# Expert slots that carry x1 with its root, shift, probability and row number, and an expert stage that scatters x2 itself

## Chip, cores and metric

One core of a Trainium2 chip. The metric is the time on the device in microseconds; of the kernel before, the median of three runs is 4792.92 us (4785.94 to 4794.37).

## The reference, cut to what matters

Two layers on N = 20000 nodes of width D = 256. Only the end of the first layer and the start of the second are touched. Eight experts take at most C = 3125 rows each; a row that finds its expert full keeps x1.

```python
x1 = x + gnn(layernorm(x)) + mix(layernorm(x))
h = layernorm(x1)
probs = softmax(h @ gate_w + gate_b)
idx = argmax(probs); prb = probs[idx]
pos = (cumsum(one_hot(idx)) * one_hot(idx)).sum(-1) - 1
kept = pos < C
buf[idx, pos] = h                     # kept rows only
y = relu(buf @ w1 + b1) @ w2 + b2     # one expert at a time
x2 = x1 + nan_to_num(y[idx, pos] * prb * kept, nan=0, posinf=1e4, neginf=-1e4)
xn = layernorm(x2)                    # and on to the second layer
```

## The kernel before

The kernel is a row of stages with a barrier of all engines between them. `update_and_gate` goes through 40 groups of 512 rows, makes x1, stores it, normalises it, picks the expert of each row and scatters the normalised rows to their places in `slots` by indirect DMA. `expert_layers` goes through 56 blocks of 448 slots (seven for each expert; four experts' weights are held at a time, and the blocks take turns among the four). A block that lies beyond its expert's count skips its matmuls, but not the work of the other engines. It writes its rows to `y`. `combine_and_project` takes the 40 groups again: it gathers each row's y, weighs it by the probability, replaces what is not finite, adds x1, stores x2, normalises it and projects it. Each engine has a fixed order of work within a stage, and semaphores tie the engines together.

Of the kernel before, what the change touches and what calls it, by code (L numbers as in the profile page):

```python
# [25 lines left out]
P = 128  # L26
# [30 lines left out]
BLANK = (EXPERTS * MB + 1) * MT * J * D // P // BLANKS  # L57
assert BLANK * BLANKS * P == (EXPERTS * MB + 1) * MT * J * D and BLANKS < G
# [249 lines left out]
class HeadGram:  # L308
# [3 lines left out]
    def __init__(self, c, nc, T, C):  # L312
# [7 lines left out]
        self.blank = sb(c, nc, "h_blank", [P, BLANK])  # L320
        self.s_blank = sem(c, nc, "h_s_blank")
        self.gram = sb(c, nc, "h_gram", [P, KC, P + 1])
# [71 lines left out]
    def scalar_step(self, act, g, b, u, k, more):  # L394
        self.mark(act, g * EU + k)
        if k == 0 and g < BLANKS:
            act.dma_start(self.T["slots"].rearrange("r d -> (r d)").rearrange("(p n) -> p n", p=P)
                          [:, g * BLANK:g * BLANK + BLANK], self.blank[:, :]).then_inc(self.s_blank, 16)
# [36 lines left out]
    def vector_begin(self, v):  # L435
        v.memset(self.zero[:, :], 0.0)
        v.memset(self.blank[:, :], 0.0)
# [838 lines left out]
def update_and_gate(nc, T, C):  # L1276


    NX, NA, N1, NL, B = 4, 6, 5, 4, 2
    BJ = B * J  # L1280
    assert G % B == 0
    with Stage(nc) as c:
# [3 lines left out]
        x1_t = sb(c, nc, "b_x1", [P, N1, J, D])  # L1286
        xl_t = sb(c, nc, "b_xl", [P, NL, J, D])
# [7 lines left out]
        sd = sb(c, nc, "b_sd", [P, 2, BJ])  # L1295
        rs = sb(c, nc, "b_rs", [P, 2, BJ])
        nb = sb(c, nc, "b_nb", [P, 2, BJ])
# [15 lines left out]
        sent = [sem(c, nc, f"b_sent{b}") for b in range(NL)]  # L1313
# [13 lines left out]
        s_sd = sem(c, nc, "b_s_sd")  # L1327
        s_rs = sem(c, nc, "b_s_rs")
        s_xl = sem(c, nc, "b_s_xl")
# [8 lines left out]
        def _(sp):  # L1338
# [21 lines left out]
        def _(pool):  # L1360
# [26 lines left out]
            for b in range(NL):  # L1387
                pool.wait_ge(sent[b], 16 * J * len(range(b, G, NL)))
# [53 lines left out]
        def _(act):  # L1442
# [33 lines left out]
        def _(v):  # L1476
# [8 lines left out]
            def update(g):  # L1485
# [4 lines left out]
                after(v, s_xl, g - N1 + 1)  # L1490
                for h in range(2):
                    v.wait_ge(s_mm, g * J + 2 * h + 2)
                    v.tensor_tensor(x1[:, 2 * h:2 * h + 2, :], px[h][:, :, 0:D], x_t[:, g % NX, 2 * h:2 * h + 2, :], ALU.add)
# [4 lines left out]
                for j in range(J):  # L1498
                    i = v.scalar_tensor_tensor(x1[:, j, :], ag[:, j, 0:D], inv[:, j:j + 1], x1[:, j, :], ALU.mult, ALU.add)
                i.then_inc(s_x1, 1)  # L1500
                v.wait_ge(s_x1, g + 1)
                for j in range(J):
                    i = v.bn_stats(stats[:, j, :], x1[:, j, :])
# [18 lines left out]
            def choose(n):  # L1522
# [7 lines left out]
                step.then(v.tensor_tensor(lg[:, :, :], lg[:, :, :], over(pos), ALU.subtract))  # L1530
                v.tensor_copy(C["gap"][:, at, :], lg[:, :, :])
# [10 lines left out]
            def places(n):  # L1542
                at = slice(n * BJ, n * BJ + BJ)
                for g in (n * B - 2 * B, n * B - 2 * B + 1):
                    if g >= 0:
                        v.wait_ge(sent[g % NL], 16 * J * (g // NL) + 16 * J)
# [11 lines left out]
                v.tensor_copy(C["kept"][:, at], kept)  # L1558
                step.then(v.tensor_scalar(far, kept, -FAR, FAR, ALU.mult, ALU.add))
                v.tensor_tensor(C["from"][:, at], slot, kept, ALU.mult)  # L1560
# [25 lines left out]
def expert_layers(nc, T, C, beside):  # L1586

    SETS, FC, R = 4, FF // P, MT  # L1590
    NX, NW = 4, J * MT
    total = EXPERTS * MB
    per = SETS * MB
    with Stage(nc) as c:
        xe = sb(c, nc, "m_xe", [R, NX, J, D])
# [6 lines left out]
        yt = sb(c, nc, "m_yt", [R, 2, J, D])  # L1602
# [5 lines left out]
        y_out = [sem(c, nc, f"m_y_out{b}") for b in range(2)]  # L1608
        names = ("go", "pt", "xt", "h", "even", "odd", "y", "yt", "beside", "read")
# [8 lines left out]
        def slot_rows(dram, n):  # L1618
            e, _, w = place(n)
            a = (e * MB + w) * NW  # L1620
            return dram[a:a + NW, :].rearrange("(p j) d -> p j d", j=J)
# [10 lines left out]
        def _(sp):  # L1632
            def load(n):
                after(sp, S["pt"], n - NX + 1)
                sp.dma_start(xe[:, n % NX], slot_rows(T["slots"], n)).then_inc(x_in[n % NX], 16)

            for n in range(NX):
                load(n)
            for n in range(total):
                if n + NX < total:  # L1640
                    load(n + NX)
                sp.wait_ge(S["yt"], n + 1)
                sp.dma_start(slot_rows(T["y"], n), yt[:, n % 2]).then_inc(y_out[n % 2], 16)
            for b in range(2):
                sp.wait_ge(y_out[b], 16 * (total // 2))

        @block.gpsimd
        def _(pool):
            for e in range(SETS):
                load_weights(pool, e)  # L1650
            beside(pool, S["beside"], 0, 1)
            for e in range(SETS, EXPERTS):
                last = per - SETS + e % SETS
                pool.wait_ge(S["y"], last + 1)
                pool.wait_ge(S["yt"], last + 1)
                load_weights(pool, e)
            pool.wait_ge(S["beside"], 16 * (ET + 1))

        @block.tensor
        def _(pe):  # L1660
            def turn(n):
                pe.wait_ge(x_in[n % NX], 16 * (n // NX) + 16)
                after(pe, S["xt"], n)
                for k in range(KC):
                    for j in range(J):
                        i = pe.transpose(pxt[:, k, j * R:(j + 1) * R], xe[:, n % NX, j, k * P:(k + 1) * P], C["ident"][0:R, 0:R])
# [17 lines left out]
            def second(n, tokens):  # L1684
                e, k, w = place(n)
                b = n % 2
                after(pe, S["yt"], n - 1)
# [32 lines left out]
        def _(act):  # L1720
            for n in range(total + 1):
                if n < total:
                    act.wait_ge(S["pt"], n + 1)
                    if n > 0:
                        act.wait_ge(S["h"], n * FC)
                    act.copy(xt[:, :, :], pxt[:, :, 0:NW]).then_inc(S["xt"], 1)  # L1726
                if n < total:
                    after(act, S["y"], n - 1)
                    for f in range(0, FC, 2):
                        act.wait_ge(S["h"], n * FC + f + 1)  # L1730
                        act.activation(ht[:, n % 2, f, :], ph[f % 2][:, 0:NW], ACT.Relu, bias=b1[:, place(n)[1], f:f + 1])\  # L1731
                            .then_inc(S["even"], 1)

        @block.vector
        def _(v):
            for t in (*ph, *py):
# [3 lines left out]
            def output(n):  # L1740
                v.wait_ge(S["y"], n + 1)
                after(v, y_out[n % 2], 16 * (n // 2))
                v.tensor_tensor(yt[:, n % 2], py[n % 2][0:R, :, :], b2[0:R, place(n)[1], :].unsqueeze(1).to_broadcast([R, J, D]),  # L1743
                                ALU.add).then_inc(S["yt"], 1)

            for n in range(total):
                after(v, S["y"], n - 1)
                for f in range(1, FC, 2):
                    v.wait_ge(S["h"], n * FC + f + 1)
                    v.tensor_scalar(ht[:, n % 2, f, :], ph[f % 2][:, 0:NW], b1[:, place(n)[1], f:f + 1], 0.0, ALU.add, ALU.max)\  # L1750
                        .then_inc(S["odd"], 1)
                if n > 0:
                    output(n - 1)
            output(total - 1)
# [3 lines left out]
def combine_and_project(nc, T, C):  # L1758


    NX, NY, NL, NH = 5, 6, 4, 3
    with Stage(nc) as c:
        x1_t = sb(c, nc, "d_x1", [P, NX, J, D])
        yg_t = sb(c, nc, "d_yg", [P, NY, J, D])
        xl_t = sb(c, nc, "d_xl", [P, NL, J, D])
        hp_t = sb(c, nc, "d_hp", [P, NH, J, EW])
        fin = sb(c, nc, "d_fin", [P, J, D], I32)
        sg = sb(c, nc, "d_sg", [P, J, D])
        neg = sb(c, nc, "d_neg", [P, J, D])
# [10 lines left out]
        gap = C["gap"]  # L1780
# [10 lines left out]
        got = [sem(c, nc, f"d_got{b}") for b in range(NY)]  # L1791
        x2o = [sem(c, nc, f"d_x2o{b}") for b in range(NX)]
# [3 lines left out]
        names = ("par", "aw", "wh", "ex", "wt", "z", "x2", "rs", "xl", "pt", "tr", "mm", "hp", "mq", "qe", "qt", "step")  # L1796
# [851 lines left out]
```

## Time and profile before

| what | before |
|---|---|
| the profiled execution, us | 4779.54 |
| its span, us | 4777.6 |
| PE busy over the span | 3426.2 us, 72% |
| DVE busy over the span | 2903.3 us, 61% |
| POOL busy over the span | 1958.8 us, 41% |
| first scatter to slots (L1375) | 707.4 us |
| last scatter to slots | 1077.9 us |
| first load of slots (L1635) | 1088.0 us |
| last output of the expert stage (L1743) | 1952.71 us |
| combine, 1960 to 2340: replacing what is not finite, mean ns of each on DVE (L1984 to L1987) | 687, 802, 679, 1225 |
| the same stretch: DVE L1988 and L1990 (adding x1), mean ns | 1352, 1226 |
| the same stretch: ACT weighing y (L1917), mean ns of one of four in a group | 520 |
| a full block in the expert stage, on PE: first product (L1677), second (L1693) | 13.82 us, 13.98 us |
| expert stage, one relu on DVE (L1750, four in a block), mean ns | 680 |
| update, 760 to 1040: gathers and scatters on POOL, mean ns | 970, 998 |

Times are microseconds of one profiled execution. PE is TensorE's matmuls, PEld its weight loads, DVE VectorE, ACT ScalarE, POOL GpSimd and SP SyncE; L1743 is line 1743 of the kernel. PEq is PE's sequencer. "Idle before" is the time that an engine waited ahead of a group, and the arrow names what ended that wait.

### The profile page before, as it was taken

The numbers are of one execution on the slowest core, as the hardware profiler recorded it, in microseconds if no ns is written. First come the engines' busy times: TensorE is split into PE (matmuls) and PEld (weight loads), VectorE is DVE, ScalarE is ACT, GpSimd is POOL, SyncE is SP. The second block draws the span as 40 slices with busy tenths as digits, with TensorE's granted clock in tenths as the row PEclk, the third lists the DMA queues.
The fourth block names the chain that finished last, engine by engine and source line by source line (L and its number), as shares of the span: only waits on it lengthen the run. The fifth ranks groups of instructions, "written<-read, shape, count | busy, mean of one in ns | idle before, by whom it ended". The sixth has DMA issues, their size and how long they took to land. (4 is left out here: it accounts for less than half of the span.)

```text
span 4777.6 us, 51441 instructions
## 1 busy us (share of the span) xinstructions
PE 3426.2 (72%) x14805; PEld 2537.6 (53%) x14805; DVE 2903.3 (61%) x8282; ACT 1559.5 (33%) x3628; POOL 1958.8 (41%) x1953
## 2 busy tenths in 40 slices
PE   6867656657988999687759985977662000699998
PEld 5655535544665666444437774866551000656666
DVE  7889948861133122499958996758776998800001
ACT  2268833331122122377743331323332000022221
POOL 0066647777750000377747630027542442022221
PEclk9977768878999999899979997989996555599999
DMA  7889868743135122488957754768885887021110
GB/s 245 289 301 321 295 177 271 245 158 110 36 90 157 36 63 63 141 284 278 274 183 235 230 169 166 245 215 301 294 279 206 283 282 234 10 74 59 59 53 29
DMA packets 302140, 888.49 MB, mean 186 GB/s; under 512 B 64870, under 2 KB 113355, under 8 KB 296737
## 3 DMA queue, kind: packets, MB, share of 16 engines
q1 hardware_dynamic: 203200, 637.69, 38.9%
q0 software_dynamic: 93184, 221.17, 16.5%
q10 hardware_dynamic: 5472, 26.15, 1.3%
q8 instruction: 143, 2.34, 0.2%
q14 instruction: 141, 1.15, 0.1%
HBM read 452.11 MB, written 442.68 MB: 187 GB/s over the span
## 5 line engine op out<-in xcount | busy, mean ns | idle before, releaser
L1693 PE MATMUL m_py<-m_w,m_ht 128*112 128x256 f32 x1856 | 405.4, 379 | 0.0
L1677 PE MATMUL m_ph<-m_xt,m_w 128*128 128x448 f32 x928 | 367.4, 555 | 36.4 <-ACT m_xt L1726 28.1
L979 POOL DMA_INDIRECT e_msg<-t_z,k_lane_i x235 | 245.2, 1043 | 335.3 <-POOLq L92 227.0
L1848 POOL DMA_INDIRECT d_yg<-t_y,k_from x160 | 168.5, 1053 | 502.8 <-POOLq L92 454.1
L1693 PEld LDWEIGHTS m_py<-m_w,m_ht 128*112 128x112 f32 x1856 | 326.1, 177 | 69.9
L2509 DVE TENSOR_TENSOR n_yt<-n_py,n_b 128x1024 f32<-128x1024 f32 x20 | 24.5, 1225 | 530.5 <-PE n_py L2474 530.5
L1731 ACT ACTIVATE m_ht<-m_ph,m_b 128x448 f32<-128x448 f32 x224 | 133.2, 635 | 642.4 <-PE m_ph L1677 418.7
L1750 DVE TENSOR_SCALAR m_ht<-m_ph,m_b 128x448 f32<-128x448 f32 x224 | 145.5, 680 | 296.6 <-PE m_ph L1677 294.8
L2296 PE MATMUL s_pc<-s_cnt,k_ones 128*128 128x7 f32 (+1 forms) x26 | 7.7, 368 | 437.1 <-DVE s_cnt L2318 400.8
L1100 POOL DMA_INDIRECT e_msg<-t_hp,k_src_pos x235 | 243.3, 1035 | 136.3 <-DVE e_run L1222 71.3
L1743 DVE TENSOR_TENSOR m_yt<-m_py,m_b 112x1024 f32<-112x1024 f32 x56 | 68.3, 1220 | 376.7 <-PE m_py L1693 375.5
L1677 PEld LDWEIGHTS m_ph<-m_xt,m_w 128*128 128x128 f32 x928 | 179.8, 196 | 210.3 <-issue 165.8
L2465 PE MATMUL n_ph<-n_xt,n_w 128*128 128x512 f32 x640 | 279.9, 596 | 2.4 <-ACT n_xt L2495 2.4
L2474 PE MATMUL n_py<-n_w,n_ht 128*128 128x256 f32 x1280 | 279.4, 379 | 0.0
L1100 POOL DMA_INDIRECT e_msg<-t_hp,k_lane_i x235 | 230.6, 981 | 107.7 <-issue 66.2
L2474 PEld LDWEIGHTS n_py<-n_w,n_ht 128*128 128x128 f32 x1280 | 241.8, 190 | 32.6 <-issue 0.5
L1901 PE MATMUL d_php<-d_wh,d_tr 128*128 128x264 f32 x640 | 191.5, 423 | 88.9 <-ACT d_tr L1938 88.8
L1581 POOL DMA_INDIRECT k_src_pos<-t_last,k_lane_i x236 | 223.3, 946 | 77.9 <-issue 77.9
L2438 POOL DMA_INDIRECT out<-n_yt,k_row_i x80 | 79.0, 987 | 412.7 <-DVE n_yt L2511 394.4
L2089 PE MATMUL f_php<-f_wh,f_tr 128*128 128x258 f32 x940 | 245.5, 384 | 0.0
L2499 ACT ACTIVATE n_ht<-n_ph,n_b 128x512 f32<-128x512 f32 x160 | 110.0, 688 | 410.2 <-PE n_ph L2465 410.2
L2296 PEld LDWEIGHTS s_pc<-s_cnt,k_ones 128*128 128x128 f32 x26 | 6.5, 310 | 438.3 <-DVE s_cnt L2318 400.9
(405 smaller groups left out, 8965.2 us busy)
## 6 DMA issues: line engine op xcount, KB each, us to landing
t_sums<-e_run SPq DMA_DIRECT2D x94, 660.0 KB, 3.9
t_sel<-g_row SPq DMA_DIRECT2D x40, 1026.0 KB
f_s<-t_sums SPq DMA_DIRECT2D x47, 660.0 KB
t_hp<-f_hp SPq DMA_DIRECT2D x47, 645.0 KB, 3.3
t_sums<-e_run SPq DMA_DIRECT2D x47, 645.0 KB, 5.6
t_slots<-h_blank ACTq DMA_DIRECT2D x38, 672.0 KB
m_xe<-t_slots SPq DMA_DIRECT2D x56, 448.0 KB, 5.0
t_y<-m_yt SPq DMA_DIRECT2D x56, 448.0 KB
```

Of the source, the lines that this page charges most:

```text
L979: pool.indirect_dma_start(msg[:, i % NM, :], None, table, bass.IndirectOffsetOnAxis(ap=C["lane_i"][:, i, 0:1], axis=0)).then_inc(g_in[i % ...
L1100: pool.indirect_dma_start(msg[:, i % NM, :], None, T[table], bass.IndirectOffsetOnAxis(ap=index(i), axis=0))\
L1581: pool.indirect_dma_start(C["src_pos"][:, i:i + 1], None, T["last"], bass.IndirectOffsetOnAxis(ap=node, axis=0))\
L1677: i = pe.matmul(ph[f % 2][:, 0:NW], w1[:, k, c_, f * P:(f + 1) * P], xt[:, c_, :], start=(c_ == 0), stop=(c_ == KC - 1))
L1693: i = pe.matmul(py[b][0:R, j, :], ht[:, b, f, j * R:(j + 1) * R], w2[:, k, f, :], start=(f == 0), stop=(f == FC - 1))
L1731: act.activation(ht[:, n % 2, f, :], ph[f % 2][:, 0:NW], ACT.Relu, bias=b1[:, place(n)[1], f:f + 1])\
L1750: v.tensor_scalar(ht[:, n % 2, f, :], ph[f % 2][:, 0:NW], b1[:, place(n)[1], f:f + 1], 0.0, ALU.add, ALU.max)\
L1848: pool.indirect_dma_start(yg_t[:, g % NY, j, :], None, T["y"], bass.IndirectOffsetOnAxis(ap=C["from"][:, g * J + j:g * J + j + 1], axis=0))\
L1901: o = pe.matmul(php[i % 4][:, 0:EW], tr_t[:, i // J % 2, k, i % J * P:(i % J + 1) * P], wh[:, k, :], start=(k == 0), stop=(k == KC - 1))
L2089: o = pe.matmul(php[i % 4][:, 0:EW2], tr_t[:, i % 2, k, :], wh[:, k, :], start=(k == 0), stop=(k == KC - 1))
L2465: i = pe.matmul(ph[f % 2][:, :], w1[:, k, f * P:(f + 1) * P], xt[:, k, :], start=(k == 0), stop=(k == KC - 1))
L2474: i = pe.matmul(py[n % 2][:, j, :], ht[:, n % 2, f, j * P:(j + 1) * P], w2[:, f, :], start=(f == 0), stop=(f == FC - 1))
```

## The change

The row that is scattered to a slot is x1 itself with four numbers behind it (RW = D + 4): the reciprocal root, the shift, the probability and the row number. The update stage stores x1 as the first content of x2. The root is worked out on DVE with `inverse_root` (ten small operations), and the softmax of the winner in this stage too. The expert stage normalises each block on ACT, weighs the result, replaces what is not finite, adds x1 and scatters the rows to x2 with four indirect DMAs a block; the weights are loaded on SyncE's queue. The combine stage loads x2 and keeps its normalisation and projections. The tensors x1 and y are gone. `end` holds the six DVE operations that `combine` held. Unused slots get a row number out of bounds.

```diff
...
+RW = D + 4
+BLANK = (EXPERTS * MB + 1) * J // BLANKS
+assert BLANK * BLANKS == (EXPERTS * MB + 1) * J and BLANKS < G
...
-                sp.dma_start(rows(T["x1"], g), x1_t[:, g % N1]).then_inc(outs[g % N1], 16)
+                sp.dma_start(rows(T["x2"], g), x1_t[:, g % N1, :, 0:D]).then_inc(outs[g % N1], 16)
...
             def scatter(g):
                 pool.wait_ge(s_io, g // B + 1)
-                pool.wait_ge(s_xl, g + 1)
                 for j in range(J):
                     a = g % B * J + j
                     pool.indirect_dma_start(T["slots"], bass.IndirectOffsetOnAxis(ap=io[:, g // B % 2, a:a + 1], axis=0),
-                                            xl_t[:, g % NL, j, :], None, bounds_check=top, oob_is_err=False)\
-                        .then_inc(sent[g % NL], 16)
+                                            x1_t[:, g % N1, j, :], None, bounds_check=top, oob_is_err=False)\
+                        .then_inc(sent[g % N1], 16)
...
-            def norm(g):
-                n, a = g // B, g % B * J
-                act.wait_ge(s_rs, n + 1)
-                after(act, sent[g % NL], 16 * J * (g // NL))
-                for j in range(J):
-                    o = act.activation(xl_t[:, g % NL, j, :], x1_t[:, g % N1, j, :], ACT.Identity,
-                                       bias=nb[:, n % 2, a + j:a + j + 1], scale=rs[:, n % 2, a + j:a + j + 1])
-                o.then_inc(s_xl, 1)
+            def chances(n):
+                act.wait_ge(s_gap, n + 1)
+                act.activation(ex[:, :, :], lg[:, :, :], ACT.Exp).then_inc(s_ex, 1)
 
             turned(0)
             for n in range(G // B):
                 turned(n * B + 1)
                 if n > 0:
-                    norm(n * B - 2)
+                    chances(n - 1)
                 if n * B + 2 < G:
                     turned(n * B + 2)
-                if n > 0:
-                    norm(n * B - 1)
-                act.wait_ge(s_ve, n * B + 2)
-                act.activation(sd[:, n % 2], ve[:, n % 2], ACT.Sqrt).then_inc(s_sd, 1)
-            for g in range(G - 2, G):
-                norm(g)
+            chances(G // B - 1)
...
-                after(v, s_xl, g - N1 + 1)
+                after(v, sent[g % N1], 16 * J * (g // N1))
...
+            def tail(n, k):
+                b = n * B % N1
+                return x1_t[:, b:b + B, :, D + k]
+
+            def pairs(a):
+                return a.rearrange("p (a j) -> p a j", a=B)
+
             def scales(n):
-                v.wait_ge(s_sd, n + 1)
-                after(v, s_xl, (n - 1) * B)
-                step.then(v.reciprocal(rs[:, n % 2], sd[:, n % 2]))
-                v.scalar_tensor_tensor(nb[:, n % 2], mv[:, :, 0], -1.0, rs[:, n % 2], ALU.mult, ALU.mult).then_inc(s_rs, 1)
+                v.wait_ge(s_ve, n * B + 2)
+                inverse_root(v, step, rs[:, n % 2], ve[:, n % 2], nt)
+                v.scalar_tensor_tensor(tail(n, 1), pairs(mv[:, :, 0]), -1.0, pairs(rs[:, n % 2]), ALU.mult, ALU.mult)
+                v.tensor_copy(tail(n, 0), pairs(rs[:, n % 2]))
+                v.tensor_copy(tail(n, 3).bitcast(I32), pairs(C["ids"][:, n * BJ:n * BJ + BJ]))
...
+                v.wait_ge(s_ex, n + 1)
+                step.then(v.tensor_reduce(far, ex[:, :, :], AX.X, ALU.add))
+                step.then(v.reciprocal(tail(n, 2), pairs(far)))
...
-    NX, NW = 4, J * MT
+    NX, NY, NW = 6, 4, J * MT
...
         def _(sp):
             def load(n):
-                after(sp, S["pt"], n - NX + 1)
-                sp.dma_start(xe[:, n % NX], slot_rows(T["slots"], n)).then_inc(x_in[n % NX], 16)
-
-            for n in range(NX):
+                after(sp, S["end"], n - NX + 1)
+                sp.dma_start(xe[:, n % NX], slot_rows(n)).then_inc(x_in[n % NX], 16)
+
+            for n in range(2):
                 load(n)
-            for n in range(total):
-                if n + NX < total:
-                    load(n + NX)
-                sp.wait_ge(S["yt"], n + 1)
-                sp.dma_start(slot_rows(T["y"], n), yt[:, n % 2]).then_inc(y_out[n % 2], 16)
-            for b in range(2):
-                sp.wait_ge(y_out[b], 16 * (total // 2))
+            for e in range(SETS):
+                load_weights(sp, e)
+            for n in range(2, total):
+                load(n)
+                old = n - 3
+                if per - SETS <= old < per:
+                    sp.wait_ge(S["sum"], old + 1)
+                    load_weights(sp, SETS + old % SETS)
 
         @block.gpsimd
         def _(pool):
-            for e in range(SETS):
-                load_weights(pool, e)
-            beside(pool, S["beside"], 0, 1)
-            for e in range(SETS, EXPERTS):
-                last = per - SETS + e % SETS
-                pool.wait_ge(S["y"], last + 1)
-                pool.wait_ge(S["yt"], last + 1)
-                load_weights(pool, e)
+            top = pool.to_reg(NP - 1)
+            for n in range(total):
+                if n < total - 8:
+                    beside(pool, S["beside"], n, total - 8)
+                pool.wait_ge(S["end"], n + 1)
+                for j in range(J):
+                    pool.indirect_dma_start(T["x2"], bass.IndirectOffsetOnAxis(ap=io[:, n % NY, j:j + 1], axis=0),
+                                            yt[:, n % NY, j, :], None, bounds_check=top, oob_is_err=False).then_inc(y_out[n % NY], 16)
             pool.wait_ge(S["beside"], 16 * (ET + 1))
+            for b in range(NY):
+                pool.wait_ge(y_out[b], 16 * J * len(range(b, total, NY)))
...
             def turn(n):
-                pe.wait_ge(x_in[n % NX], 16 * (n // NX) + 16)
+                pe.wait_ge(S["xl"], n + 1)
                 after(pe, S["xt"], n)
                 for k in range(KC):
                     for j in range(J):
-                        i = pe.transpose(pxt[:, k, j * R:(j + 1) * R], xe[:, n % NX, j, k * P:(k + 1) * P], C["ident"][0:R, 0:R])
+                        i = pe.transpose(pxt[:, k, j * R:(j + 1) * R], xl[:, n % 2, j, k * P:(k + 1) * P], C["ident"][0:R, 0:R])
...
-            for n in range(total + 1):
-                if n < total:
-                    act.wait_ge(S["pt"], n + 1)
-                    if n > 0:
-                        act.wait_ge(S["h"], n * FC)
-                    act.copy(xt[:, :, :], pxt[:, :, 0:NW]).then_inc(S["xt"], 1)
-                if n < total:
-                    after(act, S["y"], n - 1)
-                    for f in range(0, FC, 2):
-                        act.wait_ge(S["h"], n * FC + f + 1)
-                        act.activation(ht[:, n % 2, f, :], ph[f % 2][:, 0:NW], ACT.Relu, bias=b1[:, place(n)[1], f:f + 1])\
-                            .then_inc(S["even"], 1)
+            def norm(n):
+                act.wait_ge(x_in[n % NX], 16 * (n // NX) + 16)
+                after(act, S["pt"], n - 1)
+                for j in range(J):
+                    x = xe[:, n % NX, j, :]
+                    i = act.activation(xl[:, n % 2, j, :], x[:, 0:D], ACT.Identity, bias=x[:, D + 1:D + 2], scale=x[:, D:D + 1])
+                i.then_inc(S["xl"], 1)
+
+            def weigh(n):
+                act.wait_ge(S["sum"], n + 1)
+                for j in range(J):
+                    i = act.mul(yt[:, n % NY, j, :], yt[:, n % NY, j, :], xe[:, n % NX, j, D + 2:D + 3])
+                i.then_inc(S["z"], 1)
+
+            norm(0)
+            norm(1)
+            for n in range(total):
+                act.wait_ge(S["pt"], n + 1)
+                after(act, S["h"], n * FC)
+                act.copy(xt[:, :, :], pxt[:, :, 0:NW]).then_inc(S["xt"], 1)
+                if n + 2 < total:
+                    norm(n + 2)
+                after(act, S["y"], n - 1)
+                for f in range(0, FC, 2):
+                    act.wait_ge(S["h"], n * FC + f + 1)
+                    act.activation(ht[:, n % 2, f, :], ph[f % 2][:, 0:NW], ACT.Relu, bias=b1[:, place(n)[1], f:f + 1])\
+                        .then_inc(S["even"], 1)
+                if n > 1:
+                    weigh(n - 2)
+            weigh(total - 2)
+            weigh(total - 1)
...
-            def output(n):
+            def add_up(n):
                 v.wait_ge(S["y"], n + 1)
-                after(v, y_out[n % 2], 16 * (n // 2))
-                v.tensor_tensor(yt[:, n % 2], py[n % 2][0:R, :, :], b2[0:R, place(n)[1], :].unsqueeze(1).to_broadcast([R, J, D]),
-                                ALU.add).then_inc(S["yt"], 1)
+                after(v, y_out[n % NY], 16 * J * (n // NY))
+                v.tensor_copy(io[:, n % NY, :], xe[:, n % NX, :, RW - 1].bitcast(I32))
+                v.tensor_tensor(yt[:, n % NY], py[n % 2][0:R, :, :], b2[0:R, place(n)[1], :].unsqueeze(1).to_broadcast([R, J, D]),
+                                ALU.add).then_inc(S["sum"], 1)
+
+            def end(n):
+                y = yt[:, n % NY]
+                v.wait_ge(S["z"], n + 1)
+                after(v, S["end"], n)
+                v.tensor_scalar(neg[:, :, :], y, 0.0, -1.0e4, ALU.is_lt, ALU.mult)
+                v.tensor_scalar(sg[:, :, :], y, 0.0, 1.0e4, ALU.is_gt, ALU.mult)
+                step.then(v.tensor_scalar(fin[:, :, :], y, 0.0, 0.0, ALU.mult, ALU.is_equal))
+                step.then(v.tensor_tensor(sg[:, :, :], sg[:, :, :], neg[:, :, :], ALU.add))
+                step.then(v.copy_predicated(sg[:, :, :], fin[:, :, :], y))
+                v.tensor_tensor(y, xe[:, n % NX, :, 0:D], sg[:, :, :], ALU.add).then_inc(S["end"], 1)
 
             for n in range(total):
                 after(v, S["y"], n - 1)
                     v.wait_ge(S["h"], n * FC + f + 1)
                     v.tensor_scalar(ht[:, n % 2, f, :], ph[f % 2][:, 0:NW], b1[:, place(n)[1], f:f + 1], 0.0, ALU.add, ALU.max)\
                         .then_inc(S["odd"], 1)
+                if n > 1:
+                    end(n - 2)
                 if n > 0:
-                    output(n - 1)
-            output(total - 1)
+                    add_up(n - 1)
+            add_up(total - 1)
+            end(total - 2)
+            end(total - 1)
...
-            def gather(g):
-                after(pool, S["x2"], g - NY + 1)
-                for j in range(J):
-                    pool.indirect_dma_start(yg_t[:, g % NY, j, :], None, T["y"],
-                                            bass.IndirectOffsetOnAxis(ap=C["from"][:, g * J + j:g * J + j + 1], axis=0))\
-                        .then_inc(got[g % NY], 16)
...
-            def scale(g):
-                act.wait_ge(got[g % NY], 16 * J * (g // NY) + 16 * J)
-                for j in range(J):
-                    o = act.mul(yg_t[:, g % NY, j], yg_t[:, g % NY, j], C["w"][:, g * J + j:g * J + j + 1])
-                o.then_inc(S["z"], 1)
...
-            def combine(g):
-                x, y = x1_t[:, g % NX], yg_t[:, g % NY]
-                v.wait_ge(S["z"], g + 1)
-                v.tensor_scalar(neg[:, :, :], y, 0.0, -1.0e4, ALU.is_lt, ALU.mult)
-                v.tensor_scalar(sg[:, :, :], y, 0.0, 1.0e4, ALU.is_gt, ALU.mult)
-                step.then(v.tensor_scalar(fin[:, :, :], y, 0.0, 0.0, ALU.mult, ALU.is_equal))
-                step.then(v.tensor_tensor(sg[:, :, :], sg[:, :, :], neg[:, :, :], ALU.add))
-                step.then(v.copy_predicated(sg[:, :, :], fin[:, :, :], y))
+
+            def statistics(g):
+                x = x_t[:, g % NX]
                 v.wait_ge(ins[g % NX], 16 * (g // NX) + 16)
-                v.tensor_tensor(x, x, sg[:, :, :], ALU.add).then_inc(S["x2"], 1)
-                v.wait_ge(S["x2"], g + 1)
...
```

## Rows read from the trace of the kernel before

**Rows 1.** Busy time in stretches of the update, expert and combine stages.
```profile
core 0: us, PE busy (x) PEld busy (x) DVE busy (x) ACT busy (x) POOL busy (x), PEclk, DMA share, GB/s
740.00:860.00 120.00, 80.31 (x343) 63.00 (x341) 101.63 (x438) 43.16 (x110) 91.63 (x94) 0.83 0.80 266
...
1500.00:1900.00 400.00, 384.73 (x1527) 261.82 (x1526) 86.92 (x115) 75.25 (x115) 5.39 (x8) 0.99 0.22 68
...
2160.00:2340.00 180.00, 144.00 (x511) 86.38 (x512) 170.66 (x433) 131.59 (x319) 141.12 (x128) 0.99 0.86 281
```

**Rows 2.** Groups of instructions by shape, 1960 to 2340: busy, mean ns, idle before.
```profile
L1931 ACT ACTIVATE d_xl<-d_x,d_nb,d_rs 128x256 f32<-128x256 f32 x124 | 64.4, 590 | 56.7 <-DVE d_nb L2008 56.7
...
L1988 DVE COPY_PREDICATED d_sg<-d_fin,d_yg 128x1024 f32<-128x1024 int32 x31 | 41.9, 1352 | 1.1
```

**Rows 3.** Timeline of the expert stage: outputs on DVE, start and length.
```profile
1378.52 1.22 DVE L1743 TENSOR_TENSOR m_yt<-m_py,m_b 112x1024 f32<-112x1024 f32 x1
...
1416.44 1.22 DVE L1743 TENSOR_TENSOR m_yt<-m_py,m_b 112x1024 f32<-112x1024 f32 x1
```

**Rows 4.** Chain that ended last: the last stage's weights, start and length.
```profile
4177.22 11.68 DMA n_b<-in_ffn_b
```

More of the change, by code:

```diff
@@ L319, in __init__ @@
         self.zero = sb(c, nc, "h_zero", [P, 512])
-        self.blank = sb(c, nc, "h_blank", [P, BLANK])
+        self.blank = sb(c, nc, "h_blank", [MT, BLANK, RW])
+        self.none = sb(c, nc, "h_none", [MT, BLANK])
         self.s_blank = sem(c, nc, "h_s_blank")
+        self.s_far0 = sem(c, nc, "h_s_far0")
         self.gram = sb(c, nc, "h_gram", [P, KC, P + 1])
@@ L436, in vector_begin @@
         v.memset(self.zero[:, :], 0.0)
-        v.memset(self.blank[:, :], 0.0)
+        v.memset(self.blank[:, :, 0:RW - 1], 0.0)
+        v.memset(self.none[:, :], FAR).then_inc(self.s_far0, 1)
+        v.wait_ge(self.s_far0, 1)
+        v.tensor_copy(self.blank[:, :, RW - 1].bitcast(I32), self.none[:, :])
         for b in range(2):
@@ L1276, in update_and_gate @@
 def update_and_gate(nc, T, C):
-    NX, NA, N1, NL, B = 4, 6, 5, 4, 2
+    NX, NA, N1, B = 4, 6, 8, 2
     BJ = B * J
-    assert G % B == 0
+    assert G % B == 0 and N1 % B == 0
     with Stage(nc) as c:
@@ L1312, in update_and_gate @@
         outs = [sem(c, nc, f"b_outs{b}") for b in range(N1)]
-        sent = [sem(c, nc, f"b_sent{b}") for b in range(NL)]
+        sent = [sem(c, nc, f"b_sent{b}") for b in range(N1)]
         got = [sem(c, nc, f"b_got{b}") for b in range(NA)]
@@ L1326, in update_and_gate @@
         s_ve = sem(c, nc, "b_s_ve")
-        s_sd = sem(c, nc, "b_s_sd")
-        s_rs = sem(c, nc, "b_s_rs")
-        s_xl = sem(c, nc, "b_s_xl")
+        s_gap = sem(c, nc, "b_s_gap")
+        s_ex = sem(c, nc, "b_s_ex")
         s_tot = sem(c, nc, "b_s_tot")
@@ L1386, in _ @@
                     scatter(g + a)
-            for b in range(NL):
-                pool.wait_ge(sent[b], 16 * J * len(range(b, G, NL)))
+            for b in range(N1):
+                pool.wait_ge(sent[b], 16 * J * len(range(b, G, N1)))
         @block.tensor
@@ L1502, in update @@
                 for j in range(J):
[L1503 removed]
+                    i = v.bn_stats(stats[:, j, :], x1[:, j, 0:D])
                 step.then(i)
@@ L1529, in choose @@
                 step.then(v.tensor_reduce(pos, lg[:, :, :], AX.X, ALU.max))
-                step.then(v.tensor_tensor(lg[:, :, :], lg[:, :, :], over(pos), ALU.subtract))
-                v.tensor_copy(C["gap"][:, at, :], lg[:, :, :])
+                v.tensor_tensor(lg[:, :, :], lg[:, :, :], over(pos), ALU.subtract).then_inc(s_gap, 1)
+                v.wait_ge(s_gap, n + 1)
                 step.then(v.scalar_tensor_tensor(rk[:, :, :], lg[:, :, :], 0.0, ev[:, 0, :].unsqueeze(1).to_broadcast(wide),
@@ L1594, in expert_layers @@
     with Stage(nc) as c:
-        xe = sb(c, nc, "m_xe", [R, NX, J, D])
+        xe = sb(c, nc, "m_xe", [R, NX, J, RW])
+        xl = sb(c, nc, "m_xl", [R, 2, J, D])
         w1 = sb(c, nc, "m_w1", [P, SETS, KC, FF])
@@ L1601, in expert_layers @@
         ht = sb(c, nc, "m_ht", [P, 2, FC, NW])
-        yt = sb(c, nc, "m_yt", [R, 2, J, D])
+        yt = sb(c, nc, "m_yt", [R, NY, J, D])
+        io = sb(c, nc, "m_io", [R, NY, J], I32)
+        fin = sb(c, nc, "m_fin", [R, J, D], I32)
+        sg = sb(c, nc, "m_sg", [R, J, D])
+        neg = sb(c, nc, "m_neg", [R, J, D])
         pxt = ps(c, nc, "m_pxt", [P, KC, 512])
@@ L1607, in expert_layers @@
         x_in = [sem(c, nc, f"m_x_in{b}") for b in range(NX)]
-        y_out = [sem(c, nc, f"m_y_out{b}") for b in range(2)]
-        names = ("go", "pt", "xt", "h", "even", "odd", "y", "yt", "beside", "read")
+        y_out = [sem(c, nc, f"m_y_out{b}") for b in range(NY)]
+        names = ("go", "xl", "pt", "xt", "h", "even", "odd", "y", "sum", "z", "end", "beside", "step")
         S = {n: sem(c, nc, "m_s_" + n) for n in names}
@@ L1686, in second @@
                 b = n % 2
-                after(pe, S["yt"], n - 1)
+                after(pe, S["sum"], n - 1)
                 with pe.If(w * NW < tokens[k]):
@@ L1779, in combine_and_project @@
         aa = sb(c, nc, "d_aa", [P, KC, 2 * GH])
-        gap = C["gap"]
         stats = sb(c, nc, "d_stats", [P, J, 6])
@@ L1808, in load @@
             def load(g):
-                after(sp, x2o[g % NX], 16 * (g // NX))
                 after(sp, S["xl"], g - NX + 1)
-                sp.dma_start(x1_t[:, g % NX], rows(T["x1"], g)).then_inc(ins[g % NX], 16)
+                sp.dma_start(x_t[:, g % NX], rows(T["x2"], g)).then_inc(ins[g % NX], 16)
             def store_xn(g):
@@ L1823, in _ @@
             for g in range(G + 3):
-                if g < G:
-                    sp.wait_ge(S["x2"], g + 1)
-                    sp.dma_start(rows(T["x2"], g), x1_t[:, g % NX]).then_inc(x2o[g % NX], 16)
                 if 1 <= g <= G:
@@ L1836, in _ @@
                         .then_inc(qo[(g - 3) % 2], 16)
-            for sems, n in ((x2o, NX), (xno, NL), (hpo, NH), (qo, 2)):
+            for sems, n in ((xno, NL), (hpo, NH), (qo, 2)):
                 for b in range(n):
@@ L1857, in scatter @@
                         .then_inc(sdo[g % NH], 16)
-            for g in range(NY):
-                gather(g)
             for g in range(G):
-                if g + NY < G:
-                    gather(g + NY)
-                if g > 0:
-                    scatter(g - 1)
-            scatter(G - 1)
+                scatter(g)
             for b in range(NH):
@@ L1910, in _ @@
         def _(act):
-            act.activation(gap[:, :, :], gap[:, :, :], ACT.Exp).then_inc(S["ex"], 1)
-            act.wait_ge(S["wt"], 1)
-            def scale(g):
-                act.wait_ge(got[g % NY], 16 * J * (g // NY) + 16 * J)
-                for j in range(J):
-                    o = act.mul(yg_t[:, g % NY, j], yg_t[:, g % NY, j], C["w"][:, g * J + j:g * J + j + 1])
-                o.then_inc(S["z"], 1)
             def query(g, n):
@@ L2010, in _ @@
             for g in range(G):
-                combine(g)
+                statistics(g)
                 scales(g)
@@ L2519, in scratch @@
         T[name] = nc.dram_tensor("t_" + name, shape, dt).ap()
-    for name in ("xn", "x1", "x2"):
+    for name in ("xn", "x2"):
         scratch(name, (NP, D))
@@ L2544, in build @@
             ("cut_prev", [P, ET], F32), ("cut_next", [P, ET], F32), ("fresh", [P, ET], F32),
-            ("carry_cut", [P, P], F32), ("carry_cut_t", [P, P], F32), ("inv_cnt", [P, NP // P], F32), ("gap", [P, NP // P, EXPERTS], F32), ("kept", [P, NP // P], F32),
-            ("from", [P, NP // P], I32), ("src_pos", [P, ET + 1], I32), ("sd2", [P, ET], F32), ("w", [P, NP // P], F32), ("wsel", [P, NP // P], F32), ("row_i", [P, 2, SCOLS], I32),
+            ("carry_cut", [P, P], F32), ("carry_cut_t", [P, P], F32), ("inv_cnt", [P, NP // P], F32),
+            ("src_pos", [P, ET + 1], I32), ("sd2", [P, ET], F32), ("wsel", [P, NP // P], F32), ("row_i", [P, 2, SCOLS], I32),
             ("tokens", [P, EXPERTS], I32),
```

51 lines of the change are left out of this document (16 added, 35 removed).

## The prediction

> Three stages change, with barriers between them, so each is priced by itself.
>
> Combine stage: VectorE is busy for 170.66 of 180 us [rows 1], about 11.9 us a group (380 us by 31 copies, [rows 2]). Six operations go, 5.97 us together by their means. Then TensorE sets the pace: its 144 of 180 us are 9.5 us a group, and ScalarE's wait of 1.8 us a group for the shift [rows 2] mostly goes. I estimate 10 us a group, 1.9 saved, 40 groups: -75 us, and -8 us for the gathers at its start.
>
> Expert stage: TensorE bounds it where blocks have rows, 384.73 of 400 us [rows 1]. A full block needs some 28 us of matmuls, and VectorE's extra 6 us hide in that. But many blocks are skipped, and between 1378.52 and 1416.44 [rows 3] a full block and three skipped ones take 37.9 us, so a skipped one costs about 3.3 us. Now VectorE owes each about 10.3 us (relu 2.7, adding 1.4, ending 6.0), and ScalarE normalises and weighs. Its order puts this ahead of the relus that the next full block needs. I estimate +8 us in each of five such rounds and +4 in five with two skipped: +60 us.
>
> Weights: the second set now shares SyncE's queue ahead of the slot load that ScalarE waits for before its relus. Such a load took 11.68 us [rows 4]; four of them, partly hidden, cost +40 us. The longer tail costs +10 us.
>
> Update stage: gathers and scatters stay 320, near 1.28 us each with the gap between them, and set the pace. VectorE, at 101.63 of 120 us [rows 1], gains about 0.85 us a group and comes level: +5 us.
>
> Sum: -83 + 60 + 40 + 10 + 5 = +32 us, shaded to +24 since the costs of order may overlap.
>
> The strongest way to the other side: the skipped blocks' work overlaps with the full blocks' matmuls after all, the weights arrive in time, and combine falls to TensorE's 9.5 us; then the kernel takes about 4735 us.
>
> I predict 4817 us, 8 times in 10 between 4750 and 4865. Chances: faster by over 0.2% 0.27, within 0.2% 0.10, slower by over 0.2% 0.63.

## The result and the profile after

The change makes the kernel slower: 4887.08 us (median of 4 runs) against 4793.65 us, a ratio of 1.0197 (95% interval 1.0179 to 1.0215), 93 us. The forecast was 4817 us, with a range of 4750 to 4865 us; the measured time lies above it.

Since a barrier stands between the stages, and the blocks of the expert stage can be told in both traces by their products, the two profiled executions (spans of 4777.6 and 4884.3 us, 106.7 us apart) can be laid side by side. The profiled execution of the kernel before, 4779.5 us, was about 14 us faster than the median of its runs, so the table adds up to some 13 us more than the medians differ by. A round is four blocks, one of each of the four experts whose weights are held.

| stretch | before, us | after, us | difference |
|---|---|---|---|
| up to the expert stage's first load of slots | 1088.0 | 1107.2 | +19.2 |
| to the first product of its second block | 35.4 | 48.9 | +13.5 |
| to the first product of the first round with skipped blocks (seven full blocks and two skipped ones) | 204.3 | 205.9 | +1.6 |
| four of the five rounds of one full and three skipped blocks | 149.4 | 182.4 | +33.0 |
| the change to the second set of weights, with the fifth such round | 71.5 | 136.0 | +64.5 |
| full blocks of the second set | 124.4 | 126.0 | +1.6 |
| four of the five rounds of two full and two skipped blocks | 238.7 | 260.3 | +21.6 |
| to the end of the last product | 55.6 | 60.1 | +4.5 |
| to the combine stage's first load | 11.3 | 40.0 | +28.7 |
| to its last projection | 476.0 | 393.7 | -82.3 |
| all the rest | 2323.1 | 2323.6 | +0.5 |

Busy time in stretches of the update, expert and combine stages after, which answer to [rows 1]:

```profile
core 0: us, PE busy (x) PEld busy (x) DVE busy (x) ACT busy (x) POOL busy (x), PEclk, DMA share, GB/s
740.00:860.00 120.00, 69.56 (x315) 56.00 (x314) 102.02 (x453) 18.34 (x53) 91.01 (x94) 0.76 0.77 253
...
1500.00:1900.00 400.00, 316.85 (x1168) 206.68 (x1168) 187.36 (x236) 132.24 (x252) 187.06 (x190) 0.89 0.20 58
...
2200.00:2360.00 160.00, 144.70 (x534) 89.20 (x535) 85.75 (x357) 111.18 (x267) 77.79 (x67) 1.00 0.66 223
```

In the combine stage TensorE is now busy for 144.70 of 160 us and VectorE for 85.75: the bound has gone over, as forecast. In the expert stage TensorE fell from 384.73 to 316.85 of 400 us; these are the same times and not the same blocks, as the change of weights falls in this stretch only after the change. The groups of the combine stage (2180 to 2560) show that the wait for the shift, 56.7 us in [rows 2], is gone; what is left is TensorE's wait of 37.4 us for ScalarE's copies:

```profile
L1926 PE MATMUL d_php<-d_wh,d_tr 128*128 128x264 f32 x637 | 181.2, 407 | 37.4 <-ACT d_tr L1954 37.3
...
L1947 ACT ACTIVATE d_xl<-d_x,d_nb,d_rs 128x256 f32<-128x256 f32 x158 | 83.3, 631 | 0.0
```

A round of one full and three skipped blocks, from one full block's first product to the next, took 37.4 us before and takes 45.6 us after. TensorE's first product of a full block, before and then after (start, length, and in brackets the wait ahead of it):

```profile
1401.98 13.82 PE L1677 MATMUL m_ph<-m_xt,m_w 128*128 128x448 f32 x32 [1.61 <-ACT m_xt L1726]
```

```profile
1407.39 15.04 PE L1690 MATMUL m_ph<-m_xt,m_w 128*128 128x448 f32 x32 [7.13 <-ACT m_xt L1753]
```

Besides the longer wait the product itself is 1.2 us longer: TensorE's granted clock in these two stretches was 0.89 of full before and 0.81 after.

The waits of the expert stage after (engine, line, what it waited for: us in total, times, longest):

```profile
ACT m_xl L1739 <- DMA m_xe<-t_slots: 120.1, 7, 28.9
...
PE m_ph L1690 <- ACT m_xt L1753: 67.2, 18, 8.0
PE m_ph L1690 <- ACT m_ht L1759: 63.2, 4, 18.3
```

Four waits of TensorE for a relu of ScalarE make 63.2 us, and none of them was there before. The timeline shows where one comes from:

```profile
1544.49 5.74 PE L1690 MATMUL m_ph<-m_xt,m_w 128*128 128x448 f32 x8 [6.65 <-ACT m_xt L1753]
...
1549.84 1.22 DVE L1777 TENSOR_TENSOR m_yt<-m_py,m_b 112x1024 f32<-112x1024 f32 x1
...
1551.09 0.40 SPq L1639 DMA_DIRECT2D m_w<-in_moe_w  x1
...
1553.14 0.44 SPq L1645 DMA_DIRECT2D m_xe<-t_slots  x1
...
1561.55 2.08 ACT L1739 ACTIVATE m_xl<-m_xe 112x256 f32<-112x256 f32 x4 [17.22 <-DMA m_xe<-t_slots]
1563.53 0.61 ACT L1759 ACTIVATE m_ht<-m_ph,m_b 128x448 f32<-128x448 f32 x1
1564.19 12.14 PE L1690 MATMUL m_ph<-m_xt,m_w 128*128 128x448 f32 x24 [13.96 <-ACT m_ht L1759]
```

Read it backwards. TensorE stops 13.96 us after a quarter of the block's first product, for a relu. ScalarE has been idle for 17.22 us ahead of that relu, because its order puts the normalisation of the block two further on first, and those slots are not there. SyncE issued their load only at 1553.14: it had waited for VectorE's addition at 1549.84 and then issued four loads of weights. The load then took 8.4 us to land, where the median of all such loads is 3.6 us.

At the start of the stage the issuing itself is long. SyncE issues the sixteen loads of the first four sets of weights from 1108.07 to 1129.82 us, 21.8 us, and only then the third block's slots, which ScalarE could normalise from 1140.29 us on. TensorE waited 18.3 us for the relu behind that.

The end of the expert stage: the last operation of VectorE, the last scatter, and the next stage's first load.

```profile
2150.02 1.23 DVE L1789 TENSOR_TENSOR m_yt<-m_xe,m_sg 112x1024 f32<-112x1024 f32 x1
...
2155.26 0.94 POOL L1666 DMA_INDIRECT t_x<-m_yt,m_io  x1 [0.30 <-issue]
2166.97 0.40 SPq L1848 DMA_DIRECT2D d_wh<-in_W_t  x1
```

The last product ended at 2126.94. VectorE then owed three blocks their ends (to 2151.25), GpSimd had the last four scatters to issue (to 2156.20), and 10.8 us passed until the next stage began. Before, its first load came 11.3 us after the last product; VectorE's last output of the expert stage then started at 1973.23 us, and not at 1952.71 as the table ahead of the prediction has it.

### The profile page after: what moved, and what is told of

It reads as the page before. It is cut to its first block and busy times, and to the rows that moved or that the text cites. A ratio compares the mean times of both kernels' runs of the same rounds, so it can differ in the third digit from the quotient of the medians.

```text
span 4884.3 us, 51838 instructions
## 1 busy us (share of the span) xinstructions
PE 3433.5 (70%) x14805; PEld 2547.6 (52%) x14805; DVE 3030.3 (62%) x8633; ACT 1620.0 (33%) x3755; POOL 1996.0 (41%) x1985
## 5 line engine op out<-in xcount | busy, mean ns | idle before, releaser
L1690 PE MATMUL m_ph<-m_xt,m_w 128*128 128x448 f32 x928 | 394.4, 585 | 143.7 <-ACT m_xt L1753 67.2
L1666 POOL DMA_INDIRECT t_x<-m_yt,m_io x224 | 223.6, 998 | 517.9 <-DVE m_yt L1789 462.1
L1886 POOL DMA_INDIRECT t_sd<-d_hp,k_last_i x160 | 184.5, 1153 | 226.8 <-ACT d_hp L1962 189.9
L1584 POOL DMA_INDIRECT k_src_pos<-t_last,k_lane_i x236 | 235.2, 996 | 80.9 <-issue 71.6
L2188 POOL DMA_INDIRECT g_ag<-t_sums,k_last_i x160 | 158.5, 991 | 189.8 <-DVE g_ve L141 143.4
```

The costliest lines, as they stand in the source:

```text
L1584: pool.indirect_dma_start(C["src_pos"][:, i:i + 1], None, T["last"], bass.IndirectOffsetOnAxis(ap=node, axis=0))\
L1666: pool.indirect_dma_start(T["x2"], bass.IndirectOffsetOnAxis(ap=io[:, n % NY, j:j + 1], axis=0), yt[:, n % NY, j, :], None, bounds_check=t ...
L1690: i = pe.matmul(ph[f % 2][:, 0:NW], w1[:, k, c_, f * P:(f + 1) * P], xt[:, c_, :], start=(c_ == 0), stop=(c_ == KC - 1))
L1886: pool.indirect_dma_start(T["sd1"], bass.IndirectOffsetOnAxis(ap=C["last_i"][:, g * J + j:g * J + j + 1], axis=0), hp_t[:, g % NH, j, D + ...
L2188: pool.indirect_dma_start(ag_t[:, b, j, :], None, T["sums2"], bass.IndirectOffsetOnAxis(ap=C["last_i"][:, g * J + j:g * J + j + 1], axis=0 ...
```

## The experiments

### The weights on GpSimd's queue again

```diff
 # sync
-            for n in range(2):
-                load(n)
-            for e in range(SETS):
-                load_weights(sp, e)
-            for n in range(2, total):
-                load(n)
-                old = n - 3
-                if per - SETS <= old < per: ...
+            for n in range(total):
+                load(n)
 # gpsimd
+            for e in range(SETS):
+                load_weights(pool, e)
             for n in range(total):
+                if per - SETS <= n < per:
+                    pool.wait_ge(S["sum"], n + 1)
+                    load_weights(pool, SETS + n % SETS)
```

> The changed kernel with all loads of expert weights moved back to GpSimd's queue; SyncE loads slots only, up to six blocks ahead. Theory 1 (a slot load waits in SyncE's queue behind 2 MB of weights, and ScalarE's fixed order makes its relus wait with it): the wait of 18.3 us ahead of the first block's second half and those of 13 to 18 us around the change of weights go, and the kernel takes about 4809 us, 78 us less than the change. Theory 2 (the weights' bytes slow every load, whatever its queue, as indirect scatters and rows of 1040 bytes crowd the DMA engines): the slot loads land late all the same and the kernel stays within 15 us of 4887.

Measured: 4825.60 us (median of 4), 61 us less than the change; against the kernel before a ratio of 1.0076 (1.0056 to 1.0096). TensorE's waits for a relu of ScalarE are gone. It waits twice for the weights themselves, together 20.3 us: some 10 us at the start of the stage (2.2 in the changed kernel, 8.2 before the change) and 10.56 us at the change of weights, where GpSimd's order puts the second set behind its gathers and scatters. The timeline of the latter (same columns as above):

```profile
1567.99 0.80 POOL L1639 DMA_DIRECT2D m_w<-in_moe_w  x1
...
1577.68 14.66 PE L1687 MATMUL m_ph<-m_xt,m_w 128*128 128x448 f32 x32 [10.56 <-DMA m_b<-in_moe_b]
```

The start took 37.2 us in place of 48.9, the change of weights 87.9 in place of 136.0. Theory 2, that the bytes slow every load wherever they are queued, falls. Theory 1 named the side and 4809 us; the kernel took 17 us more than that. This edit moved the weights to another queue and also let the slot loads run further ahead, so it cannot tell the queue from the order; the next one does.

### The weights on SyncE's queue, behind two more slot loads

```diff
-            for n in range(2):
+            for n in range(4):
                 load(n)
             for e in range(SETS):
                 load_weights(sp, e)
-            for n in range(2, total):
+            for n in range(4, total):
                 load(n)
-                old = n - 3
+                old = n - 5
```

> The changed kernel with the weights still on SyncE's queue, but two more slot loads issued ahead of each set: four loads before the first sets, and a second set goes in behind the load of five blocks on. Theory 1 in the form 'the order in the queue is the fault': the waits go as well, about 4815 us, a few microseconds above the kernel with GpSimd's queue since the first weights stand behind two more slot loads. In the form 'one shared queue is the fault, in any order': less than half of the 78 us comes back, over 4850 us.

Measured: 4809.90 us (median of 6), 77 us less than the change; ratio to the kernel before 1.0042 (1.0026 to 1.0057). The same queue carries the same bytes, and the time is within 5 us of the 4815 us that theory 1 gave for the order. The slowest slot load landed in 4.5 us in place of 11.0, and no wait of TensorE for a relu of ScalarE is left among the stage's waits. The start took 31.8 us (change: 48.9) and the change of weights 74.7 us (change: 136.0, before: 71.5); every other stretch of the expert stage is as it was in the changed kernel. TensorE at the place of the timeline above:

```profile
1526.02 14.99 PE L1690 MATMUL m_ph<-m_xt,m_w 128*128 128x448 f32 x32 [6.54 <-ACT m_xt L1753]
1557.90 12.19 PE L1690 MATMUL m_ph<-m_xt,m_w 128*128 128x448 f32 x32
```

The block that was broken off for 13.96 us now runs in one piece.

### No replacement of values that are not finite

```diff
-                v.tensor_scalar(neg[:, :, :], y, 0.0, -1.0e4, ALU.is_lt, ALU.mult)
-                ... (sg, fin, their sum, copy_predicated)
-                v.tensor_tensor(y, xe[:, n % NX, :, 0:D], sg[:, :, :], ALU.add).then_inc(S["end"], 1)
+                v.tensor_tensor(y, xe[:, n % NX, :, 0:D], y, ALU.add).then_inc(S["end"], 1)
```

> The changed kernel whose expert stage leaves out the replacement of values that are not finite: one VectorE operation of 1.23 us in place of six of together some 6.5 us for each block. Theory 3 (VectorE's work on skipped blocks stands ahead of what lets the next full block start): rounds of one full and three skipped blocks fall from 45.6 us to about 41, those of two full and two skipped from 64.9 to about 61, and the kernel gains 30 to 40 us, to about 4850. Rival (ScalarE's normalising and weighing alone hold the block back): rounds stay within 1 us, gain under 10 us.

Measured: 4842.66 us (one run), 44 us less than the change. The rounds with three skipped blocks fell from 45.6 to 42.4 us, those with two from 65.1 to 62.3; the way from the last product to the next stage from 40.0 to 31.2 us; the change of weights, where SyncE waits for VectorE's additions, from 136.0 to 118.8 us. One such round lies between these two lines (start, length and wait of each full block's first product):

```profile
1366.35 13.98 PE L1690 MATMUL m_ph<-m_xt,m_w 128*128 128x448 f32 x32 [4.02 <-ACT m_xt L1753]
1408.60 13.73 PE L1690 MATMUL m_ph<-m_xt,m_w 128*128 128x448 f32 x32 [4.21 <-ACT m_xt L1753]
```

So VectorE's operations hold skipped blocks back, but a round of 42.4 us is still 5.0 us longer than the 37.4 us of before. 17 of the 44 us lie in the change of weights, so these 44 us and the 77 us of the order of loads may be in part the same.

### The slots' normalisation left out as well

On top of the last two edits:

```diff
-                pe.wait_ge(S["xl"], n + 1)
+                pe.wait_ge(x_in[n % NX], 16 * (n // NX) + 16)
...
-  i = pe.transpose(pxt[...], xl[:, n % 2, j, ...], ...)
+  i = pe.transpose(pxt[...], xe[:, n % NX, j, ...], ...)
...
-            norm(0)
-            norm(1)
...
-                if n + 2 < total:
-                    norm(n + 2)
```

> Three edits at once: the weights behind two more slot loads (as before, which took 4810 us), the replacement of values that are not finite left out, and the normalisation of the slots left out too: TensorE transposes the loaded rows themselves, so ScalarE owes a skipped block its relus, its copy and the weighing alone (the experts' input is then x1 and not its normalised form; the routing is unchanged). With the six operations alone left out, rounds of one full and three skipped blocks went from 45.6 to 42.4 us and those of two and two from 64.9 to 62.1; before the change they took 37.4 and 59.7. Theory 3b (ScalarE's four normalising operations of 2.1 us for each skipped block are the rest): rounds of about 38.5 and 60.5 us, and the kernel takes about 4750 us: 4810 less 41 for the six operations in both kinds of round and at the end of the stage, less 20. Rival (the weighing, and the longer chain from block to block through it, is the rest): rounds stay at 42 and 62 us, and the kernel takes about 4770 us.

Measured: 4767.80 us (median of 5), ratio to the kernel before 0.9960 (0.9946 to 0.9974; the median of that kernel's runs beside it was 4787.15 us): the rival's time. The experts' input is x1 here and not its normalised form, so this kernel computes something else; it serves to time the order of work. The rounds took 40.9 and 62.4 us:

```profile
1384.61 13.98 PE L1690 MATMUL m_ph<-m_xt,m_w 128*128 128x448 f32 x32 [2.92 <-ACT m_xt L1751]
1425.58 13.97 PE L1690 MATMUL m_ph<-m_xt,m_w 128*128 128x448 f32 x32 [2.92 <-ACT m_xt L1751]
```

The normalisation is worth 1.5 us of a round with three skipped blocks and nothing of one with two. The rest, 3.5 and 2.7 us a round, comes with what still stands in this kernel and not in the kernel before, the weighing and the chain from addition over weighing to end; which part of that was not tried alone.

### One correction step in place of three for the root

```diff
-                inverse_root(v, step, rs[:, n % 2], ve[:, n % 2], nt)
+                inverse_root(v, step, rs[:, n % 2], ve[:, n % 2], nt, 1)
```

> The changed kernel with one correction step in place of three for the reciprocal root of the update stage alone (six small VectorE operations less for two groups; the root is less exact). Theory 4 (VectorE has become as slow as GpSimd's indirect DMAs in the update stage, so it ends late and the last scatters wait for it): the last pair of scatters no longer waits 10 us, the last scatter to slots starts 10 to 18 us earlier than 1097.6 us, all later stages keep their lengths. Rival (scattered rows of 1040 bytes or stores of x1 from strided rows are slower): the last scatter stays at 1097 us within 3.

Measured: 4883.64 us (one run), 3 us less than the change; the last scatter to slots started at 1095.1 us in place of 1097.6. Theory 4 falls in its simple form, and the 2.5 us are within the 3 us that the rival gave. VectorE did get its operations back but spent them waiting: from 760 to 1030 it waited 37.9 us for TensorE's projections, in the changed kernel 20.9 us. First the changed kernel's row, then this one's:

```profile
DVE b_x L1487 <- PE b_px L1423: 20.9, 26, 1.4
```

```profile
DVE b_x L1487 <- PE b_px L1423: 37.9, 27, 1.8
```

TensorE's timeline in the changed kernel, with its wait for VectorE's counts, and then in this one, right behind that wait, here 7.2 us long:

```profile
859.07 0.61 PE L1428 MATMUL b_pg<-b_cum,k_tri 128*128 128x16 f32 x2 [8.38 <-DVE b_cum L1542]
...
860.83 2.02 PE L1423 MATMUL b_px<-k_wr,b_tr 128*128 128x272 f32 x4
...
863.07 1.26 PE L1423 MATMUL b_px<-k_wr,b_tr 128*128 128x272 f32 x4
```

```profile
938.89 2.02 PE L1423 MATMUL b_px<-k_wr,b_tr 128*128 128x272 f32 x4
941.13 2.02 PE L1423 MATMUL b_px<-k_wr,b_tr 128*128 128x272 f32 x4
943.38 1.36 PE L1423 MATMUL b_px<-k_wr,b_tr 128*128 128x272 f32 x4
944.79 1.08 PE L1423 MATMUL b_px<-k_wr,b_tr 128*128 128x272 f32 x4
```

Four products take 2.02 us at the lower of the clock's two levels and 1.08 us at the upper one. In the changed kernel one such group is slow after a wait of 8.4 us, here two after a wait of 7.2 us; in the kernel before, up to 950 us, it is one or two by turns, after waits of 5.4 to 5.8 us. The length of the wait alone does not explain the number. Two groups of rows (a pair) share one set of counts. In the steady part of both kernels pairs follow each other at some 20.5 us, which is also what GpSimd's sixteen issues of 1.28 us take.

What the change took from VectorE is its lead. The places of the seventeenth pair on VectorE, and GpSimd's first scatter of it, before and then after:

```profile
1012.06 0.16 DVE L1561 TENSOR_TENSOR b_io<-b_m 128x8 int32<-128x8 f32 x1
...
1037.97 1.00 POOL L1375 DMA_INDIRECT t_slots<-b_xl,b_io  x1 [0.30 <-issue]
```

```profile
1037.25 0.17 DVE L1564 TENSOR_TENSOR b_io<-b_m 128x8 int32<-128x8 f32 x1
...
1037.90 1.01 POOL L1379 DMA_INDIRECT t_slots<-b_x,b_io  x1 [0.30 <-issue]
```

The first pair's places came at 707.0 and 708.9 us. So VectorE took 19.1 us a pair before and was 26 us ahead of GpSimd here; now it takes 20.5 us and is 0.7 us ahead. When the gathers end, GpSimd has to wait for VectorE's last pairs, twice for some 10 us, where it had none of these waits before. The rival, wider rows, was not tried by itself. An issue of a scatter starts 1.28 us after the one before it in both kernels, and no wait of VectorE for a scatter's landing stands in the changed kernel's stage, which speaks against it. What holds a pair at 20.5 us with six operations fewer stays open.

## Why the prediction had the side right and the size wrong

Forecast was a slower kernel at 4817 us, 24 us above the kernel before, from five terms: combine stage -83, skipped blocks +60, weights +40, tail +10, update stage +5, the sum shaded from +32 to +24. Measured was 4887 us, +93, above the forecast's range (4750 to 4865 us). The step that failed is the size of the weights' term, +40 us where the two profiles show some +78 us; tail and update stage were sized too small as well. The main cause of the slowdown is the order of loads on SyncE's queue: with two more slot loads issued ahead of each set of weights, and nothing else changed, the kernel took 4809.9 us in place of 4887.1. That is 77 of the 93 us. It is not the only loss: that kernel is still 16 us slower than the one before, as the losses in skipped blocks, tail and update stage outweigh the 82 us gained in the combine stage.

- **Combine stage, forecast -83 us: right.** VectorE was busy for 170.7 of 180 us and lost 6 us of work a group. From the stage's first load to its last projection it took 476.0 us and now takes 393.7, so -82.3; 12.0 us of that lie ahead of the first projection, where the gathers were (forecast 8), and 70.3 behind it (forecast 75). TensorE sets the pace now, 144.7 of 160 us. One working does not come out: 380 us by 31 copies are 12.3 us a group and not 11.9, because those 380 us start before the stage does; 476.0 us by 40 groups are 11.9.
- **Skipped blocks, forecast +60 us: right, by a mechanism that is more than one thing.** Rounds of one full and three skipped blocks went from 37.4 to 45.6 us (forecast +8), those of two and two from 59.7 to 65.1 (forecast +4); four of each make +54.6, where the forecast gives +48. There are five of each, as forecast; the fifth ones lie in the change of weights and at the end of the stage and cannot be told from what else was lost there. VectorE's work for a skipped block, given as 10.3 us, adds up to 10.1. With VectorE's six operations reduced to one, 3.2 and 2.8 us of a round came back. With ScalarE's normalisation left out too, another 1.5 us of the former. The rest comes with the weighing and the longer chain through it; neither was tried alone. Part of the loss is TensorE's clock: behind a wait of 7.1 us a full block's first product took 15.0 us at a granted clock of 0.81, where before the change it took 13.8 us at 0.89, behind a wait of 1.6 us.
- **Weights, forecast +40 us, some +78 measured: the largest part of the miss.** The mechanism was named: a slot load behind weights on one queue, with ScalarE waiting for it ahead of its relus. Its size was wrong twice. The 11.7 us was taken for a load of weights and for the whole delay of a step. The row it was read from is a load of 128 KB of biases, issued behind two loads of 1 MB of weights that themselves landed in 4.9 and 10.6 us. And SyncE does not even issue the slot load until VectorE has added up the block that frees the weights, so the delay had a wait in front of it: the change of weights took 136.0 us in place of 71.5. And the start of the stage was left out, where SyncE issues four sets of weights for 21.8 us ahead of the third block's slots: TensorE waited 18.3 us after the first quarter of the first block's first product, and the stretch grew by 13.5 us. The two make +78, of which some 8 may be the fifth round of skipped blocks. With the two more slot loads ahead, the change of weights took 74.7 us and the start 31.8, 3.6 us less than before the change. With the weights on GpSimd's queue instead, 61 us came back; TensorE then waited 10.6 us for the second set itself, and the change of weights took 87.9 us.
- **Tail, forecast +10 us, measured +28.7.** The term priced one block's chain. After the last product VectorE owed three blocks their ends, 24.3 us, then came the last four scatters, 5.0 us, and 10.8 us until the next stage's first load. Before, all of this took 11.3 us. With the six operations reduced to one it was 31.2 us in place of 40.0.
- **Update stage, forecast +5 us, measured +19.2.** The premise was that GpSimd's issues hide whatever VectorE gains. They do so up to the last gather, which started at 1036.7 us in both kernels. But VectorE added the last gathered group 28 us later (1073.3 in place of 1045.0), and GpSimd waited for it, so that the last scatter started at 1097.6 us in place of 1077.9. Level was not free: before, VectorE took 19.1 us for two groups against GpSimd's 20.5 and had run 26 us ahead by the end, which covered its work behind the last gather. Now it takes 20.5 us and is 0.7 us ahead. That the length of the root's ten small operations alone is the reason was tested and fell: with six of them gone the last scatter moved by 2.5 us. What else holds VectorE at 20.5 us stays open.
- **The shading of the sum from +32 to +24 had no ground.** The terms lie mostly in different stretches of time; the unshaded sum is closer, and the weights, tail and update terms, too small by 38, 19 and 14 us, are what is missing. Two of the costs do share a stretch, the change of weights: with VectorE's six operations reduced to one it took 118.8 us in place of 136.0.
- **The way to the other side**, about 4735 us, does not follow from its own terms: 40 groups at 9.5 us in place of 11.9, 8 us at the start, and the tail and update terms make some 4704 us.

The Trainium skill, page "DMA: Bandwidth & Descriptors", section "Two DMAs through the same engine are not ordered", says that within one queue of a DMA engine descriptors start in order. The trace fits this: behind the weights a slot load took 8.4 us to land, against a median of 3.6. Its section "Issuing engines are not separate DMA queues" says that issuing from several engines at once saves only the time of issuing, which is usually small beside the transfer. Here that time was not small, 21.8 us for sixteen loads, and a wait for VectorE stood in the same order of work: another engine's queue gave back 61 us. The order alone, on the same queue, gave back 77.

## What to carry to other kernels

When a load moves to another engine's queue, look at what stands behind it there, and who waits for that with other work queued up: here a slot load held up a normalisation, that a relu, and that TensorE, and two loads more of lookahead were worth 77 us. Work that is moved off a saturated engine is free only where the engine that takes it has slack at that moment, and slack that looks idle may be a lead that the end of the stage lives on. So ask about the short units (here skipped blocks) and the end of the stage, not about the average. Add up such costs without a discount unless they fall in the same stretch of time.

## What the hardware showed that was not expected

Taking work from VectorE between two of TensorE's products did not shorten the update stage. In the changed kernel TensorE waits 8.4 us for VectorE's counts before its projections, and one group of four products then runs at the clock's lower level (2.02 us, against 1.08 at the upper one). With six small operations of VectorE fewer the wait is 7.2 us, but two groups run at the lower level, and VectorE's wait for the projections rose from 20.9 to 37.9 us in 270 us. The granted clock was 0.76 of full in the steady part of the update stage in both of these kernels, and 0.78 to 0.83 in the kernel before. The Trainium skill, page "TensorE: Matmul & The Clock Gate", section "Loop structure matters more than you think", puts it as "Whether your matmuls stay warm is determined by your loop nest"; this trace agrees in so far as the slow groups stand right behind the wait that the order of the counts makes. Why the shorter wait has more of them is not shown.

A megabyte of weights landed in a median of 8.7 us (longest 10.9) when SyncE issued it, in the changed kernel with the six small operations fewer. When GpSimd issued it the median was 10.3 us (longest 17.4) with the weights put back on its queue, and 16.6 us (longest 25.7) in the kernel before. Other traffic differs between these kernels, so the difference is not shown to be the issuing engine's.
